# Moving 24 V projection units of the last head pair into its own attention

## What was changed

The units become nine batches instead of eight. Batch 7 (the last pair's) keeps all K and Q units and the V units of tiles 0 and 4; the V units of the other six tiles form batch 8, filled into the last pair's own attention at 12/5 slots a step (a slot is two V matmuls) until it is done. Those six tiles are streamed a second time: three of them in the attention before, three in the last one. Weights of the last stage go to other places: the output weights in two pieces, the feed-forward weights in four, of which two (6 of 16 rows) load at the start of the last attention and two (10 rows) when batch 8 is done; the first two `ybuf` loads move behind these.

```diff
+LATE_V = (1, 5, 2, 6, 3, 7)
+def units(t5, v=True):
+    return ([("k", 0, t5), ("k", 1, t5)] + ([("q", 0, t5), ("q", 1, t5)] if t5 < 4 else [])
+            + ([("v", tc, t5) for tc in range(4)] if v else []))
+BATCH = [[u for t5 in range(8) for u in units(t5)] for hg in range(NHG - 1)]
+BATCH.append([u for t5 in (0, 1, 2, 3, 5, 6, 7, 4) for u in units(t5, t5 not in LATE_V)])
+BATCH.append([("v", tc, t5) for t5 in LATE_V for tc in range(4)])
...
+def filled(g, s):
+    if g == NHG:
+        return min(N_FILL[g], (s + 1) * 12 // 5)
+    n = sum(f <= s for f in FIRST)
+    return GROUP_FILL * n + (N_FILL[g] - GROUP_FILL * NG) * (s + 1) // NS
...
-        u2 = at("u2", 0, [128, NIC, D], BF16)
-        wq2 = [at("wq2a", 64, [128, NIC // 2, D], BF16), at("wq2b", 152, [128, NIC // 2, D], BF16)]
+        wo_piece = [at("wo_a", 0, [128, 12, D], BF16), at("wo_b", 152, [128, 4, D], BF16)]
+        wq_piece = [at(f"wq2_{i}", kb, [128, n, D], BF16) for i, (kb, n) in enumerate(((168, 4), (57, 2), (65, 8), (49, 2)))]
...
             def load_stream(m):
-                t5 = m % 8
+                g, t5 = ALL_STREAM[m]
...
-                    y.wait_ge(p_u, NU * ((m - 3) // 8) + UIDX[("v", 3, (m - 3) % 8)] + 1)
+                    y.wait_ge(p_u, stream_end(m - 3))
...
+            y.wait_ge(p_u, UB[NHG])
+            y.wait_ge(p_nrm, NN * NHG)
+            load_wq(0, 0, 4)
+            load_wq(1, 4, 2)
+            m0 = SB[NHG]
+            load_stream(m0 + 3)
+            store_attn(NHG - 1, 0)
+            load_stream(m0 + 4)
+            load_stream(m0 + 5)
             store_attn(NHG - 1, 1)
+
+            y.wait_ge(p_u, UB[NHG + 1])
+            load_wq(2, 6, 8)
+            load_wq(3, 14, 2)
+
+            y.wait_ge(l_y1st[0], 16 * (OWN // 2))
+            y.wait_ge(l_y1st[1], 16 * (OWN // 2))
+            load_y(0)
+            load_y(1)
             load_at(0)
...
-            g.wait_ge(p_u, NU * NHG)
+            g.wait_ge(p_u, UB[NHG])
+            g.wait_ge(p_nrm, NN * NHG)
             g.wait_ge(p_pv, NS * (NHG - 1))
-            g.dma_start(u2[:, :, :], woT.rearrange("(c p) o -> p c o", p=128)).then_inc(l_wo, 16)
+            for piece, c in ((0, slice(0, 12)), (1, slice(12, 16))):
+                g.dma_start(wo_piece[piece][:, :, :], woT.rearrange("(c p) o -> p c o", p=128)[:, c, :]).then_inc(l_wo, 16)
...
             for hg in range(NHG):
-                fill = projections(hg + 1) if hg + 1 < NHG else iter(())
+                fill = projections(hg + 1)
...
-                    n_fill = filled(s) - (filled(s - 1) if s else 0)
+                    n_fill = filled(hg + 1, s) - (filled(hg + 1, s - 1) if s else 0)
```

More of the change, by code:

```diff
@@ L30, with uid, stream_end @@
 MAGIC = 12582912.0
[L34 to L40, removed]
+LATE_V = (1, 5, 2, 6, 3, 7)
[5 more added lines that the diff above has]
+BATCH.append([("v", tc, t5) for t5 in LATE_V for tc in range(4)])
+UB = [sum(len(b) for b in BATCH[:g]) for g in range(len(BATCH) + 1)]
+NORMED = [[n for n, u in enumerate(b) if u[0] != "v"] for b in BATCH]
+NN = len(NORMED[0])
+STREAM = [list(dict.fromkeys(u[2] for u in b)) for b in BATCH]
+SB = [sum(len(b) for b in STREAM[:g]) for g in range(len(BATCH) + 1)]
+ALL_STREAM = [(g, t5) for g, b in enumerate(STREAM) for t5 in b]
+def uid(hg, unit):
+    g = hg if unit in BATCH[hg] else hg + 1
+    return UB[g] + BATCH[g].index(unit)
+def stream_end(m):
+    g, t5 = ALL_STREAM[m]
+    return UB[g] + max(n for n, u in enumerate(BATCH[g]) if u[2] == t5) + 1
 STEPS = [(qg, dc, side, k) for qg in range(4) for dc in range(2) for side in range(2) for k in range(4 * qg + 4)]
@@ L51, with unit_ends @@
 F_END = [4 * min(t + 3, OWN) + 4 * (t + 1) for t in range(OWN)]
-def unit_ends():
+def unit_ends(g):
     ends, n = [], 0
-    for u in range(NU):
-        n += 8 if UNITS[u][0] == "v" else 16
+    for u in range(len(BATCH[g])):
+        n += 8 if BATCH[g][u][0] == "v" else 16
         ends.append(n)
-        n += u - 2 in NORMED
+        n += u - 2 in NORMED[g]
     return ends, n
-UNIT_END, N_FILL = unit_ends()
+UNIT_END, N_FILL = zip(*(unit_ends(g) for g in range(len(BATCH))))
 GROUP_FILL = 8
[L68 to L74, removed]
+def filled(g, s):
[3 more added lines that the diff above has]
+    return GROUP_FILL * n + (N_FILL[g] - GROUP_FILL * NG) * (s + 1) // NS
+DONE_AT = [[min(s for s in range(NS) if filled(g, s) >= end) for end in UNIT_END[g]] for g in range(len(BATCH))]
 def build():
@@ L235, in build @@
         chsc = [at(f"chsc{i}", 162 + i, [128, 512], BF16) for i in range(2)]
-        u2 = at("u2", 0, [128, NIC, D], BF16)
-        wq2 = [at("wq2a", 64, [128, NIC // 2, D], BF16), at("wq2b", 152, [128, NIC // 2, D], BF16)]
[L239 to L243, removed]
+        wo_piece = [at("wo_a", 0, [128, 12, D], BF16), at("wo_b", 152, [128, 4, D], BF16)]
+        wq_piece = [at(f"wq2_{i}", kb, [128, n, D], BF16) for i, (kb, n) in enumerate(((168, 4), (57, 2), (65, 8), (49, 2)))]
+        wo_row = [(p, i) for p, n in zip(wo_piece, (12, 4)) for i in range(n)]
+        wq_row = [(p, i) for p, n in zip(wq_piece, (4, 2, 8, 2)) for i in range(n)]
+        ybuf = [at(f"ybuf{i}", kb, [128, D]) for i, kb in enumerate((184, 192, 100, 108, 116))]
+        xmC = at("xmC", 124, [128, D])
+        xq2b = [at(f"xq2b{i}", 132 + 4 * i, [128, D], BF16) for i in range(2)]
+        xq2T = [at(f"xq2T{i}", 140 + 4 * i, [128, NIC, 128], BF16) for i in range(2)]
+        atb = [at(f"atb{i}", kb, [128, NIC, 128], BF16) for i, kb in enumerate((200, 148))]
         ps = ctx.enter_context(nc.psum_tensor("ps", [128, 4096], F32))
@@ L359, in _, with load_wq @@
                 load_stream(m)
-            for hg in range(NHG):
-                m0 = 8 * (hg + 1)
+            def load_wq(piece, ic, n):
+                y.dma_start(wq_piece[piece][:, :, :], s_wq[ic:ic + n, :, :].rearrange("c p f -> p c f")).then_inc(l_wq, 16)
+            for hg in range(NHG - 1):
+                m0 = SB[hg + 1]
                 store_attn(hg, 0)
[L363 to L384, removed]
-            store_attn(NHG - 1, 1)
+                load_stream(m0 + 3)
+                store_attn(hg, 1)
+                load_stream(m0 + 4)
+                load_stream(m0 + 5)
+                store_attn(hg, 2)
+                for m in range(m0 + 6, m0 + 11):
+                    load_stream(m)
+                store_attn(hg, 3)
+            y.wait_ge(p_u, UB[NHG])
[3 more added lines that the diff above has]
+            m0 = SB[NHG]
+            load_stream(m0 + 3)
+            store_attn(NHG - 1, 0)
+            load_stream(m0 + 4)
+            load_stream(m0 + 5)
+            store_attn(NHG - 1, 1)
+            y.wait_ge(p_u, UB[NHG + 1])
[5 more added lines that the diff above has]
+            load_y(1)
             load_at(0)
@@ L431, in _ @@
                 if hg >= 2:
-                    g.wait_ge(p_u, NU * (hg - 1))
+                    g.wait_ge(p_u, UB[hg - 1])
                 c0 = hg * 256
@@ L473, in _, with projections @@
                     ffn_chunk(t, oc)
-            def projections(hg):
+            def projections(g):
+                hg = min(g, NHG - 1)
                 st = hg % 2
                 e.wait_ge(l_w[st], 48 * (hg // 2 + 1))
[L479 to L482, removed]
+                for u, (kind, j, t5) in enumerate(BATCH[g]):
+                    n = UB[g] + u
+                    m = SB[g] + STREAM[g].index(t5)
+                    if u == 0 or BATCH[g][u - 1][2] != t5:
                         e.wait_ge(l_str[m % 3], 16 * (m // 3 + 1))
@@ L498, in projections @@
                             yield
-                    if u - 2 in NORMED:
-                        q = NN * hg + NORMED.index(u - 2)
+                    if u - 2 in NORMED[g]:
+                        q = NN * hg + NORMED[g].index(u - 2)
                         e.wait_ge(a_nsq, q + 1)
@@ L514, in scores @@
                 kcol = (16 * side + k) * 128
-                e.wait_ge(v_ev, NU * hg + 1 + max(UIDX[("q", dc, qg)], UIDX[("k", dc, 4 * side + k // 4)]))
+                e.wait_ge(v_ev, 1 + max(uid(hg, ("q", dc, qg)), uid(hg, ("k", dc, 4 * side + k // 4))))
                 if g >= 3:
@@ L527, in values @@
                     e.wait_ge(v_att, NG * hg + FIRST.index(s))
-                e.wait_ge(v_ev, NU * hg + 1 + UIDX[("v", kt % 4, kt // 4)])
+                e.wait_ge(v_ev, 1 + uid(hg, ("v", kt % 4, kt // 4)))
                 e.wait_ge(a_exp, g + 1)
@@ L565, in o_tile @@
                 if t == 0:
-                    e.wait_ge(l_wo, 16)
+                    e.wait_ge(l_wo, 32)
                 for oc in range(4):
@@ L570, in o_tile @@
                     for ic in range(NIC):
-                        mm = e.matmul(bank(n_c % 8), atb[t % 2][:, ic, :], u2[:, ic, oc * 512:(oc + 1) * 512],
+                        mm = e.matmul(bank(n_c % 8), atb[t % 2][:, ic, :],
+                                      wo_row[ic][0][:, wo_row[ic][1], oc * 512:(oc + 1) * 512],
```

(35 more changed lines are left out.)

## What the kernel has to compute

```python
x = x + 0.5 * ffn(layernorm(x), w_ffn)
x = x + attention(layernorm(x), wq, wk, wv, wo)      # 16 heads of 128, causal
x = x + 0.5 * ffn(layernorm(x), w_ffn)

def attention(x, wq, wk, wv, wo):
    q, k, v = (heads(x @ w.T) for w in (wq, wk, wv))
    e = where(causal, q @ k.T / sqrt(128), -inf)
    return merge(softmax(e) @ v) @ wo.T
```

## The kernel as it stood

| | before |
|---|---|
| time, median of 3 runs | 2775.13 us (2773.06 to 3208.94) |
| profiled execution, time / span | 2766.14 us / 2764.6 us |
| TensorE busy | 2582.1 us, 93% |
| ScalarE busy | 1293.5 us, 47% |
| VectorE busy | 1132.1 us, 41% |
| chain that ended last | TensorE 81%, DMA 7%, VectorE 5%, issue 3%, ScalarE 2% |
| V matmuls, 128x256, x4096 | 604.9 us, mean 273 ns |
| exponentials, x1280 | 784.3 us, mean 624 ns |
| streamed tile, 2048 KB, x64 | 8.3 us from issue to landing |

### Profiler output for the unedited kernel

One profiled execution on the slowest core, in us unless ns is written; L12 is line 12 of the kernel. 1 busy time (PEld: TensorE's weight loads), 2 busy tenths in 40 slices (PEclk: granted clock), 3 DMA queues, 4 the chain that ended last, 5 costly groups with the idle time before them and its releaser, 6 DMA issues.

```text
span 2764.6 us, 52209 instructions; the slowest of 8 cores (2736.5 to 2764.6 us)
## 1 busy us (share of the span) xinstructions
PE 2582.1 (93%) x17090; PEld 1495.9 (54%) x17090; DVE 1132.1 (41%) x2495; ACT 1293.5 (47%) x1841; POOL 56.7 (2%) x81
## 2 busy tenths in 40 slices
PE   0868789999999999999999999999999989999999
PEld 0323334446666666666666666666666644444444
DVE  5846567743333233233233233233233223544443
ACT  4735445541155555555555555555555575111110
POOL 0000000000000000000000000000000000000000
PEclk9989999999999999999999999999999999999999
DMA  9499999967452352352352352352322194434332
GB/s 301 124 208 236 199 224 238 250 152 171 148 120 74 110 125 76 108 124 76 109 123 75 110 123 76 108 124 78 115 70 77 32 224 122 129 109 121 109 98 76
DMA packets 325254, 364.14 MB, mean 132 GB/s; under 512 B 204160, under 2 KB 269712, under 8 KB 312720
## 3 DMA queue, kind: packets, MB, share of 16 engines
q1 hardware_dynamic: 266144, 293.63, 38.4%
q0 software_dynamic: 58864, 67.19, 13.0%
HBM read 276.96 MB, written 67.11 MB: 124 GB/s over the span
## 4 chain that ended last, share of the span: by engine, by line
PE 81%; DMA 7%; DVE 5%; issue 3%; ACT 2%; SPq 1%; DVEq 0%; POOL 0%; ACTq 0%; POOLq 0%
PE ps L493 23%; PE ps L490 16%; PE ps L533 9%; PE ps L518 8%; PE ps L571 8%; PE ps L585 8%; PE ps L454 7%; DMA xqTb<-xqb 4%; ACT Pt L711 2%; PE ps L507 1%; DMA s_y1own<-y1b 1%; DMA stage<-wfT 1%; DVE st_am L767 1%; DVE bn L759 1%; DVE wq L844 1%
## 5 line engine op out<-in xcount | busy, mean ns | idle before, releaser
L711 ACT ACTIVATE Pt<-ps,negc 128x512 bf16<-128x512 f32 (+3 forms) x1280 | 784.3, 624 | 658.1 <-PE ps L518 647.2
L490 PE MATMUL ps<-wv_sl,ylstr 128*128 128x256 bf16 x4096 | 604.9, 273 | 0.0
L493 PE MATMUL ps<-ylstr,wk_sl 128*128 128x512 bf16 x2048 | 565.9, 379 | 0.0
L454 PE MATMUL ps<-wq,xqTb 128*128 128x512 bf16 x1920 | 436.1, 391 | 63.5 <-DMA xqTb<-xqb 61.5
L533 PE MATMUL ps<-Vh,Pt 128*128 128x129 bf16 x4352 | 460.8, 222 | 34.9 <-ACT Pt L711 10.8
L533 PEld LDWEIGHTS ps<-Vh,Pt 128*128 128x128 bf16 x4352 | 339.2, 98 | 225.1 <-issue 81.9
L518 PE MATMUL ps<-Qt,Kt 128*128 128x512 bf16 (+3 forms) x1280 | 448.3, 351 | 0.3
L490 PEld LDWEIGHTS ps<-wv_sl,ylstr 128*128 128x128 bf16 x4096 | 380.8, 98 | 92.0
L454 PEld LDWEIGHTS ps<-wq,xqTb 128*128 128x128 bf16 x1920 | 191.6, 100 | 308.0 <-issue 95.8
L493 PE MATMUL ps<-ylstr,wq_sl 128*128 128x512 bf16 x1024 | 286.9, 379 | 0.0
L493 PEld LDWEIGHTS ps<-ylstr,wk_sl 128*128 128x128 bf16 x2048 | 185.3, 98 | 149.4
(11 more groups left out here) (99 smaller groups left out, 1677.0 us busy)
## 6 DMA issues: line engine op xcount, KB each, us to landing
ylstr<-s_ylT SPq DMA_DIRECT2D x64, 2048.0 KB, 8.3
xbuf<-x SPq DMA_DIRECT2D x29, 1024.0 KB, 7.5
stage<-wfT SPq DMA_DIRECT2D x16, 1024.0 KB, 31.8
s_y1own<-y1b POOLq DMA_DIRECT2D x16, 1024.0 KB, 13.5
s_ylT<-ylnT POOLq DMA_DIRECT2D x32, 512.0 KB, 8.6
ybuf<-s_y1own SPq DMA_DIRECT2D x16, 1024.0 KB, 5.0
y_out<-ybuf SPq DMA_DIRECT2D x16, 1024.0 KB, 4.6
wk_sl<-wkT POOLq DMA_DIRECT2D x8, 1024.0 KB, 17.6
```

Of the source, the lines that this page charges most:

```text
L454: mm = e.matmul(bank(n % 8), xqT_of(t)[:, ic, :], wq[:, ic, oc * 512:(oc + 1) * 512], start=(ic == 0), stop=(ic == NIC - 1))
L490: mm = e.matmul(pbank[n % 2][:, 0:256], ylstr[m % 3][:, j, ic, :], wsl[st]["v"][:, ic, :], start=(ic == 0), stop=(ic == NIC - 1))
L493: mm = e.matmul(pbank[n % 2], wsl[st][kind][:, ic, j * 128:(j + 1) * 128], ylstr[m % 3][:, :, ic, :], start=(ic == 0), stop=(ic == NIC - 1))
L711: a.activation(out=Pt[g % 4][:, off:512], in_=Sps[g % 3][:, off:512], func=AF.Exp, bias=negc[hg % 2][:, dc:dc + 1]).then_inc(a_exp, 1)
```

## A guess before measuring

TensorE was taken to bound the seven attentions with projections, ScalarE the last, where the DMA engines are full. Minus 42, plus 15, plus 16 gave minus 11 us: 2764 us, range 2745 to 2783.

## On the chip

Slower: a run takes 0.76% more time than it did.

| | before | after |
|---|---|---|
| median of 10 runs | 2774.1 us | 2790.87 us |
| span of the profiled execution | 2764.6 us | 2788.4 us |
| ratio after / before | | 1.0076, 95% interval 1.0051 to 1.0101 |

By the ratio the change made the kernel 0.76% slower, about 21 us. In some executions of every kernel here one die ran at a lower granted clock; the medians contain these, the ratios and the profiles leave them out.

The account below looks back on a forecast made before the run.

Parts of the forecast that it names:

- The gain: Attention before the last: TensorE limits it, so moving out 24 V units, 384 matmuls of 256 columns, saves 42 us.
- The fill's price in the last attention: First 80 of the last attention's 160 steps: TensorE then paces them, 71 us instead of some 56, plus 15 us.
- The feed: Last attention: three late tiles land near 47, 66 and 80 us, wanted near 36, 48 and 60; plus 16 us.
- The step behind it: Sync queue, last attention: behind 3 MB of weights at about 0.11 MB/us, the first late tile lands near 47 us.
- The forecast's 0.11 MB/us: Sync queue's rate, taken from output weights and as many bytes of other weights landing after 75.4 and 79.6 us.
- The way to a slower kernel: Last attention: tiles land only when output weights are done, near 75 us; fill halts at step 40; about 2786 us.

## Looking back

### Why the prediction was wrong

The main cause of the slowdown is one wait: in the last attention TensorE stood still for 39.7 us (34.1 to 39.3 us on the other cores) for the fourth of the six tiles that are streamed again for the late V units. It landed at 2244.5 us of the profile, together with the end of the output weights at 2244.4 us. With the output weights asked for later, and nothing else changed, no wait for a tile was left and the kernel took 2747.67 us, 0.72% less than before, where the change as made took 0.76% more.

The forecast was 2764 us, 11 us faster than before, as a sum of three terms.

- The gain, 42 us out of the attention before the last, because TensorE limits it: right. That attention went from 207.5 to 168.3 us, 39 us. V matmuls cost what half of a 512-column matmul costs, a little less than the upper bound of 44 us.
- The fill's price in the last attention, 15 us, because TensorE then paces the first 80 steps: right in kind, a few us short. Without the late loads the last attention took 131.4 us, with the output weights moved 133.1 us, against 113.4 us before: 18 to 20 us.
- The feed, 16 us of waits: this is the term that failed, and it alone turned the sign. It measured 39.7 us. The step behind it was that the fourth tile lands about 47 us after the stage's start, behind 3 MB of feed-forward weights in the sync queue, at 0.11 MB/us. It landed after 81.6 us (2244.5 less 2162.9). These weights, from 2196.7 to about 2225 us, and the tile took 47 to 48 us together, as reckoned, at 1.33 MB in 12 us beside the output weights. The missing 34 us lie ahead of them, where the queue was counted wrong. The third tile, meant for the attention before, was asked for only at 2166 us, 3 us into the stage, and was on its way until 2182 us. A store of 256 KB followed, which landed 29.2 us after its issue, at 2196.7 us. Neither was in the sum.
- By bytes such a store is small, 2 to 3 us at 0.11 MB/us. But the two queues took equal numbers of packets (445 to 448 in the 12 us in which the sync queue moved 0.24 MB), and the store consists of small ones. With this store, and a second one that stood behind the fourth tile, asked for only after all the late tiles, the wait for the fourth tile fell from 39.7 to 22.0 us.
- The Trainium skill, "DMA: Bandwidth & Descriptors", section "Queues, rings and completion order", says that each DMA engine goes round between the queues that have work, a packet at a time. This trace agrees, as the profile counts packets (339 beside 337 in another 12 us).
- The trace of the kernel before already showed it. A store of the same size, asked for at 2204.92 us, led the sync queue there as well. From 2212 to 2220 us the two queues moved (packets, MB, share of 16 engines):

```profile
q0 software_dynamic: 303, 1.24, 95.1%
q1 hardware_dynamic: 299, 0.15, 9.4%
```

The forecast's 0.11 MB/us was a mean over this slow start, a middle of 0.11 MB/us (5.23 MB from 2228 to 2276 us) and a fast end (3.11 MB in the next 8 us, when the output weights were almost done). That it fitted the weights and the tile was luck; it could not carry over to a stretch with small packets.
- The way to a slower kernel that the prediction named, tiles landing only when the output weights are done and a fill halted at step 40, at 2786 us, is close to what happened: the halt came 41.8 us into the stage (2204.7 less 2162.9), and the time was 2790.87 us. But the tile was not held for the end of the output weights: with the store moved, it landed some 16 us before them. The outcome lay outside the forecast's range, as the wait was computed from a mean rate and not from the order of everything in the queue.

Sum as measured on the slowest cores: minus 39, plus 39.7 for the wait, plus 23.3 for the rest of the last attention (176.4 less 113.4 less 39.7) gives 24 us, the difference of the spans. The rest is 3 to 5 us above the 18 to 20 us without the wait. Part of that is TensorE's clock: after the halt it was granted 0.50, the 1.2 GHz level, until about 2247 us, as described below. Another part lies behind the fill: from its last V matmul to the last stage it took 55.0 us at a mean granted clock of 0.91, against 53.4 us at 0.97 with the output weights asked for later. What lowered the clock there was not settled.

The weights of the last stage in pieces (two for the output weights, four for the feed-forward's) were not run without the moved V units. The runs leave little for them to cost: with the output weights asked for later, all pieces in place, the last attention was only the fill longer, and the last stage took 449.2 us (2749.6 less 2300.4), the same as before (2764.6 less 2315.4).

### What to carry to other kernels

When work that needs a stream is moved into a stage in which other loads fill the DMA engines, write down everything in the stream's queue in order, count packets as well as bytes, and set the landing of each against the step that needs it; here the wait of TensorE cost at least its full length, 39.7 us. A bulk load that nobody needs until the stage's end can give way: asking for the output weights 16 units later turned 0.76% of loss into 0.72% of gain. Taking the 3 MB of weights from ahead of the tiles, by contrast, only moved part of the wait to the next tile while the other queue went on.

### What the runs showed of the hardware that was not expected

- Turns by packet. A packet of the output weights took about 0.37 us of an engine (65.6% of 12 us on 16 engines for 337), one of the sync queue about 0.20 us (34.5% for 339). Both are 4 KB at the landing side, so one queue had nearly twice the engine time for equal bytes landed. The output weights are 32-bit values in HBM and land as 16-bit ones, the sync queue's tiles and weights are 16-bit at both ends; that this is the reason was not tested.
- Issuing itself took long while the queue was backed up. On the sync queue, in order (start, duration, instruction):

```profile
2179.77 6.75 SPq L326 DMA_DIRECT2D ylstr<-s_ylT  x1
2186.62 16.06 SPq L359 DMA_DIRECT2D s_attn<-attn_sb  x1
2202.78 37.04 SPq L326 DMA_DIRECT2D ylstr<-s_ylT  x2
```

The issue of one small store took 16.06 us here, where such an issue took 0.38 us before and after (2167.51 and 2254.25 us), so later loads were also asked for late.

- The clock fell with the halt and came back within some us: windows over the end of the wait (length, busy by engine, granted clock, DMA share, GB/s).

```profile
2235.00:2244.70 9.70, 0.00 (x0) 0.00 (x0) 0.00 (x0) 0.00 (x0) 0.00 (x0) 0.50 1.02 258
2244.70:2247.00 2.30, 2.25 (x13) 1.57 (x14) 0.00 (x0) 0.23 (x1) 0.00 (x0) 0.50 0.98 291
2247.00:2249.00 2.00, 2.00 (x19) 1.57 (x17) 0.00 (x0) 1.06 (x2) 0.00 (x0) 0.74 1.00 377
2249.00:2251.00 2.00, 2.00 (x25) 1.80 (x23) 1.14 (x4) 1.14 (x3) 0.00 (x0) 1.00 1.03 424
```

After about 40 us without a matmul TensorE started at 0.50 (1.2 GHz of 2.4) and was at 1.00 again from 2249 us on; by an estimate from these windows (2.3 us at 0.50, 2 us at 0.74) the lower clock cost under 2 us.
